# First expert layer: a shorter lead of gate products used up at two places, routing in two parts, splits moved into the stage before

### What is the reference?

```python
logits = x @ router_w.T + expert_bias[None, :]
probs = jax.nn.sigmoid(logits)
top_w, top_idx = jax.lax.top_k(probs, 8)
top_w = top_w / (jnp.sum(top_w, axis=-1, keepdims=True) + 1e-09) * 2.5
combine = zeros((T, 160)).at[arange(T)[:, None], top_idx].set(top_w)
h1 = jax.nn.silu(jnp.einsum('th,eih->eti', x, w_gate))      # 128 -> 64 for each expert
h1w = h1 * combine.T[:, :, None]
routed = jnp.einsum('eti,ehi->th', h1w, w_down)             # 64 -> 128
shared = jax.nn.silu(x @ w_gate_shared.T) @ w_down_shared.T
return routed + shared
```

### What was edited?

The gate products run 12 steps ahead of the combine, not 16. Loads 9 and 15 bring only down weights: in their four steps there is no gate product, so the lead falls to 8 and then to 4. The routing's last part is done for the first 40 experts (a chunk) and then for the other 120; TensorE turns a chunk at a time and ScalarE copies it. The first weight loads, the clearing of `parts`, and the splits of the router and of the first two blocks of weights no longer wait for the cross attention's end. The normalised tiles are turned, split and multiplied by the router in halves. Eight transposes with no use (`keep_warm`) run ahead of them. The last block's down products are plain f32, with no split. The shared expert's gate product moves to step 2. The diff, cut:

```diff
+def keep_warm(k, pe, bank, times):
+    for _ in range(times):
+        pe.transpose(k.ps[:, bank, 0:P], k.ident[:], k.ident[:])
...
-    LEAD, LAG, EARLY = 16, 6, 3
-    LATE = 5
+    LEAD, LAG, EARLY = 12, 6, 2
+    LATE = 4
+    DOWNS_ONLY = (9, 15)
-    ROUTING_STEPS = 13
+    FIRST_CHUNK_STEPS, ROUTING_STEPS = 13, 19
+    DIRECT = BLOCKS - 1
...
+        def gate_block(n):
+            if n in DOWNS_ONLY:
+                return None
+            blk = n - sum(only < n for only in DOWNS_ONLY)
+            return blk if blk < BLOCKS else None
...
             def _(sp):
-                sp.wait_ge(k.x_done, tiles_added(LN_EXPERTS0))
+                sp.wait_ge(k.x_done, tiles_added(LN_CROSS0))
...
+                pool.memset(parts[:], 0.0).then_inc(s["parts_zero"], 1)
                 layernorm_pool(k, pool, LN_EXPERTS0)
                 k.recycle_semaphores(earlier)
-                pool.memset(parts[:], 0.0).then_inc(s["parts_zero"], 1)
+                pool.wait_ge(k.z_ready, tiles_to(LN_EXPERTS0))
                 weights_low(0)
+                weights_low(1)
...
+                def turn_parts(c):
+                    pe.wait_ge(s["step"], ROUTING_STEPS if c else FIRST_CHUNK_STEPS)
+                    if c:
+                        pe.wait_ge(s["hid_done"], 2 * c - 1)
+                    for t in range(NT):
+                        last = pe.transpose(parts_out(c)[:, t * P:(t + 1) * P], parts[:, t, c, :], k.ident_bf[:])
+                    last.then_inc(s["ptr"], 1)
...
+                def output_direct(w):
...
+                    pe.matmul(k.bank(YB), down(raw, w), hid[u % (R // 2)][:, w % 2, :], start=False, stop=(w == PAIRS - 1),
+                              skip_group_check=True).then_inc(s["y_units" if w < PAIRS - 1 else "y_all"], 1)
...
+                pe.wait_ge(k.x_done, tiles_added(LN_EXPERTS0))
+                keep_warm(k, pe, HB[0], 8)
                 for t in range(NT):
-                    last = transpose_normed(k, pe, LN_EXPERTS0, t, ps[:, TB, t * P:(t + 1) * P])
-                last.then_inc(s["zTr"], 1)
+                    last = transpose_normed(k, pe, LN_EXPERTS0, t, ps[:, TURNED[t // 2], t % 2 * P:(t % 2 + 1) * P])
+                    if t % 2:
+                        last.then_inc(s["zTr"], 1)
...
-                    if w == LEAD - EARLY:
-
-                        pe.wait_ge(s["step"], ROUTING_STEPS)
...
+                    if w in (LEAD - EARLY, LEAD + 2, LEAD + 2 + PER_BLOCK, LEAD + 2 + 2 * PER_BLOCK):
+                        turn_parts((w - LEAD + EARLY) // PER_BLOCK)
+                    if hidden_pair(w) is not None:
+                        hidden(w, hidden_pair(w))
                     if 0 <= w - LEAD < PAIRS and w % PER_BLOCK == 0:
                         combine((w - LEAD) // PER_BLOCK)
                     if w >= LEAD + LAG:
-                        output(w - LEAD - LAG)
+                        (output_direct if direct(w - LEAD - LAG) else output)(w - LEAD - LAG)
...
-                act.wait_ge(k.x_done, tiles_added(LN_EXPERTS0))
                 act.activation(rwh[:], k.router[:], ACT.Copy)
                 act.activation(wgsh[:], k.shared_gate[:], ACT.Copy).then_inc(s["w_split"], 1)
                 weights_high(0)
-                act.wait_ge(s["zTr"], 1)
-                act.activation(xh[:], k.bank(TB), ACT.Copy).then_inc(s["xh_ready"], 1)
+                weights_high(1)
+                for half in range(2):
+                    act.wait_ge(s["zTr"], half + 1)
+                    act.activation(xh[:, two_tiles(half)], ps[:, TURNED[half], 0:2 * P], ACT.Copy).then_inc(s["xh_ready"], 1)
...
-                layernorm_vector(k, v, LN_EXPERTS0, k.x)
                 v.wait_ge(s["w_split"], 1)
                 v.tensor_tensor(rwl[:], k.router[:], rwh[:].bitcast(F32), ALU.subtract)
                 v.tensor_tensor(wgsl[:], k.shared_gate[:], wgsh[:].bitcast(F32), ALU.subtract).then_inc(s["w_split"], 1)
+                layernorm_vector(k, v, LN_EXPERTS0, k.x)
...
+                for lo, hi in ((0, 1), (1, CHUNKS)):
...
+                    step(v.scalar_tensor_tensor(comb[:, :, columns_of], comb[:, :, columns_of], 2.5,
+                                                inv[:].unsqueeze(2).to_broadcast([P, NT, width]), ALU.mult, ALU.mult))
+                    src = comb
+                    for part in range(3):
+                        step(v.tensor_copy(part_of(part, m), by_span(src, m)))
+                        if part < 2:
+                            step(v.tensor_tensor(by_span(rest, m), by_span(src, m), part_of(part, m), ALU.subtract))
+                        src = rest
...
                 for blk in range(BLOCKS):
                     weigh(2 * blk)
                     weigh(2 * blk + 1)
-                    low(2 * blk)
+                    if blk < DIRECT:
+                        low(2 * blk)
```

More of the change, by code:

```diff
@@ L1364, in sb @@
             return k.sb(ctx, "f0_" + name, shape, dt)
+        act_h = [sb(f"act_h{r}", [P, 2, S]) for r in range(RA // 2)]
         xh, xl = sb("xh", [P, S], F32R), sb("xl", [P, S], F32R)
@@ L1375, in stage_experts_0 @@
         raw, wh, wl = ([sb(f"{n}{r}", [P, 2 * PER_BLOCK, P], dt) for r in range(WR)] for n, dt in (("raw", F32), ("wh", F32R), ("wl", F32R)))
-        act_h = [sb(f"act_h{r}", [P, 2, S]) for r in range(RA // 2)]
         hid = [sb(f"hid{r}", [P, 2, S]) for r in range(R // 2)]
@@ L1386, in stage_experts_0, with two_tiles, parts_out, hidden_pair @@
         residual_scalar, residual_tensor, residual_vector = add_transposed(k, s, LN_ATTENTION1, k.x, NT, yT, YB, CB[2:])
+        TURNED = (TB, CB[2])
+        def two_tiles(half):
+            return slice(half * 2 * P, (half + 1) * 2 * P)
         def logit_out(t):
             return ps[:, CB[t // 2], t % 2 * 256:t % 2 * 256 + NE0]
-        def parts_out(t):
-            return ps[:, CB[t // 2], :].bitcast(BF16).rearrange("p (t c n) -> p t c n", t=2, n=P)[:, t % 2, :, :]
+        def parts_out(c):
+            return ps[:, CB[0], :].bitcast(BF16)[:, 0:S]
+        def gate_block(n):
[3 more added lines that the diff above has]
+            return blk if blk < BLOCKS else None
+        def hidden_pair(w):
+            blk = gate_block(w // PER_BLOCK)
+            return None if blk is None else blk * PER_BLOCK + w % PER_BLOCK
         def halves(n):
-            return ([0] if n < BLOCKS else []) + ([1] if n >= LATE else [])
+            return ([0] if gate_block(n) is not None else []) + ([1] if n >= LATE else [])
         def columns(n):
@@ L1408, in experts, with gate_weight @@
             return d[name].rearrange("p (c j s) n -> p c s j n", j=PER_BLOCK, s=SLOTS)[:, blk // SLOTS, blk % SLOTS]
-        def weight(half, w):
+        def gate_weight(half, w):
             return half[(w // PER_BLOCK) % WR][:, w % PER_BLOCK, :]
@@ L1414, in down, with direct @@
             return half[(w // PER_BLOCK + LATE) % WR][:, PER_BLOCK + w % PER_BLOCK, :]
+        def direct(w):
+            return w >= DIRECT * PER_BLOCK
         STEPS = PAIRS + LEAD + LAG
@@ L1428, in _ @@
                         sp.dma_start(raw[n % WR][:, half * PER_BLOCK:(half + 1) * PER_BLOCK, :],
-                                     experts(("expert_gates", "expert_downs")[half], n - LATE * half)).then_inc(s[f"block_in{n % WR}"], 16)
+                                     experts(("expert_gates", "expert_downs")[half], n - LATE if half else gate_block(n))).then_inc(s[f"block_in{n % WR}"], 16)
             @block.gpsimd
@@ L1441, in low @@
                     pool.tensor_tensor(hl[u % (R // 2)][:], hid[u % (R // 2)][:], hh[u % (R // 2)][:].bitcast(F32), ALU.subtract).then_inc(s["hl_odd"], 1)
+                pool.memset(parts[:], 0.0).then_inc(s["parts_zero"], 1)
                 layernorm_pool(k, pool, LN_EXPERTS0)
                 k.recycle_semaphores(earlier)
-                pool.memset(parts[:], 0.0).then_inc(s["parts_zero"], 1)
+                pool.wait_ge(k.z_ready, tiles_to(LN_EXPERTS0))
                 weights_low(0)
+                weights_low(1)
                 for w in range(STEPS):
-                    if w % PER_BLOCK == 0 and w // PER_BLOCK + 1 < LOADS:
+                    if w and w % PER_BLOCK == 0 and w // PER_BLOCK + 1 < LOADS - 1:
                         weights_low(w // PER_BLOCK + 1)
                     i = w - LEAD
-                    if 0 <= i < PAIRS and i % PER_BLOCK == PER_BLOCK - 1:
+                    if 0 <= i < PAIRS and i % PER_BLOCK == PER_BLOCK - 1 and not direct(i):
                         low(i // 2)
@@ L1455, in _, with hidden @@
             def _(pe):
-                def hidden(w):
+                def hidden(w, p):
                     if w % PER_BLOCK == 0:
                         pe.wait_ge(s["low_out"], w // PER_BLOCK + 1)
-                    if w >= len(HB):
-                        pe.wait_ge(s["act_done"], w - len(HB) + 1)
```

(94 more changed lines are left out.)

### Where does the old version spend its time?

One profiled execution on the slowest core, in us unless ns is written; L12 is line 12 of the kernel. 1 busy time (PEld: TensorE's weight loads), 2 busy tenths in 40 slices (PEclk: granted clock), 3 DMA queues, 4 the chain that ended last, 5 costly groups with the idle time before them and its releaser, 6 DMA issues.

```text
span 443.5 us, 6401 instructions; the slowest of 8 cores (436.1 to 443.5 us)
## 1 busy us (share of the span) xinstructions
PE 353.1 (80%) x2115; PEld 253.0 (57%) x2115; DVE 294.0 (66%) x685; ACT 274.0 (62%) x544; POOL 250.7 (57%) x293
## 2 busy tenths in 40 slices
PE   0398688999879577797999999998728677577896
PEld 0277575666546345574677777775415455345785
DVE  6667867777632396666655556659487886464796
ACT  3377577777732153589788888876215788345572
POOL 3588467667540432245877787769742445394063
PEclk9998969999989798599999999999956999989699
DMA  7430000000000001143332233110060000000000
GB/s 167 90 76 2 1 0 1 2 0 2 1 1 1 1 0 57 39 122 92 96 96 65 79 95 97 47 47 25 0 254 31 1 1 2 0 0 1 2 2 13
DMA packets 28578, 17.86 MB, mean 40 GB/s; under 512 B 3640, under 2 KB 27648, under 8 KB 28544
## 3 DMA queue, kind: packets, MB, share of 16 engines
q1 hardware_dynamic: 28544, 17.44, 14.0%
HBM read 17.30 MB, written 0.13 MB: 39 GB/s over the span
## 4 chain that ended last, share of the span: by engine, by line
PE 52%; DVE 18%; POOL 13%; issue 8%; ACT 6%; DMA 1%; POOLq 0%; DVEq 0%; ACTq 0%
PE ps L278 10%; PE ps L280 9%; PE ps L279 9%; PE ps L966 4%; PE ps L939 4%; DVE ln_out L345 4%; POOL f_hl L1441 3%; PE ps L949 3%; POOL f_wl L1436 3%; POOL a_prob L1704 2%; POOL f_wl L217 2%; PE ps L903 2%; DVE f_val L2116 2%; PE ps L1877 1%; POOL ln_rstd L352 1%
## 5 line engine op out<-in xcount | busy, mean ns | idle before, releaser
L1436 POOL TENSOR_TENSOR f_wl<-f_raw,f_wh 128x1024 fp32r<-128x1024 f32 (+1 forms) x25 | 53.5, 2141 | 17.2 <-ACT f_wh L1525 17.2
L1441 POOL TENSOR_TENSOR f_hl<-f_hid,f_hh 128x1024 fp32r<-128x1024 f32 x20 | 49.1, 2453 | 21.6 <-ACT f_hh L1532 21.5
L1557 ACT ACTIVATE f_act_h<-ps 128x512 f32<-128x512 f32 x80 | 47.2, 607 | 18.9 <-PE ps L280 18.6
L1572 DVE TENSOR_TENSOR f_hid<-f_act_h,ps 128x1024 f32<-128x1024 f32 x40 | 47.0, 1216 | 11.2 <-PE ps L1470 11.2
L547 POOL TENSOR_SCALAR a_prob<-a_prob,a_rsum 128x130 f32<-128x130 f32 (+1 forms) x64 | 33.6, 542 | 32.4 <-DVE a_rsum L809 32.4
L1576 DVE TENSOR_TENSOR f_hl<-f_hid,f_hh 128x1024 fp32r<-128x1024 f32 x20 | 29.5, 1474 | 32.6 <-ACT f_hh L1532 32.6
L278 PE MATMUL ps<-f_xh,f_wh 128*128 128x512 f32 (+1 forms) x112 | 44.4, 396 | 3.0 <-POOL f_wl L1436 2.6
L1532 ACT ACTIVATE f_hh<-f_hid 128x1024 fp32r<-128x1024 f32 x40 | 42.7, 1067 | 5.5 <-DVE f_hid L1572 5.3
L279 PE MATMUL ps<-f_xh,f_wl 128*128 128x512 f32 (+1 forms) x112 | 41.8, 374 | 0.0
L280 PE MATMUL ps<-f_xl,f_wh 128*128 128x512 f32 (+1 forms) x112 | 41.6, 371 | 0.0
L662 ACT ACTIVATE a_prob<-a_prob,a_nmax 128x130 f32<-128x130 f32 (+3 forms) x64 | 35.4, 555 | 7.9 <-DVE a_nmax L797 7.9
(11 more groups left out here) (354 smaller groups left out, 978.4 us busy)
## 6 DMA issues: line engine op xcount, KB each, us to landing
f_raw<-in_expert_gates SPq DMA_DIRECT2D x20, 256.0 KB, 3.0
f_raw<-in_expert_downs SPq DMA_DIRECT2D x20, 256.0 KB, 3.3
f_dense<-in_dense_pairs SPq DMA_DIRECT2D x4, 768.0 KB, 7.7
a_qn<-in_L_attn_w_q SPq DMA_DIRECT2D x1, 512.0 KB, 5.3
a_kn<-in_L_attn_w_kv SPq DMA_DIRECT2D x1, 512.0 KB, 8.2
a_vv<-in_L_attn_w_kv SPq DMA_DIRECT2D x1, 512.0 KB, 9.1
a_vv<-in_L_attn_w_out SPq DMA_DIRECT2D x1, 512.0 KB, 4.9
x_resid<-in_x SPq DMA_DIRECT2D x1, 256.0 KB, 3.6
```

The lines of the kernel that those rows point to most:

```text
L1436: pool.tensor_tensor(wl[n % WR][:, cols, :], raw[n % WR][:, cols, :], wh[n % WR][:, cols, :].bitcast(F32), ALU.subtract).then_inc(s["low_o ...
L1441: pool.tensor_tensor(hl[u % (R // 2)][:], hid[u % (R // 2)][:], hh[u % (R // 2)][:].bitcast(F32), ALU.subtract).then_inc(s["hl_odd"], 1)
L1557: act.activation(act_h[w % RA // 2][:, w % 2, :], k.bank(HB[w % len(HB)]), ACT.Silu).then_inc(s["act_done"], 1)
L1572: v.tensor_tensor(hid[u % (R // 2)][:], act_h[u % (RA // 2)][:], ps[:, first:first + 2, :], ALU.mult).then_inc(s["hid_done"], 1)
```

### How long did it take before?

| | |
|---|---|
| median of 3 runs | 444.92 us (442.78 to 445.27) |
| the profiled execution | 444.7 us, span of the slowest core (2) 443.5 us, all cores 436.1 to 443.5 us |
| busy share of the span | PE 80%, PEld 57%, DVE 66%, ACT 62%, POOL 57% |
| mean granted TensorE clock | 0.927 on core 2 |
| cross attention's last sum; first load of experts' weights | 173.7; 173.97 us |
| first gate product of an expert; last down product | 184.45; ends 320.6 us |
| 80 silu (L1557); 40 weigh (L1572) | 607 ns; 1216 ns each |
| 25 weight remainders on POOL (L1436); 20 hidden remainders on POOL (L1441) | 2141 ns; 2453 ns each |
| 20 hidden remainders on DVE (L1576); 40 high parts on ACT (L1532) | 1474 ns; 1067 ns each |

### What was predicted before the run?

TensorE's own work bounds 230 to 295 us, the stage's start holds it before, GpSimd and VectorE after. Start gain 8.5 us, net end gain 2 us: 444.9 - 8.5 - 2 = 434.4 us, range 430 to 439.5.

### Did it help?

The edit cost 0.86% of the run time.

The changed kernel takes 447.66 us (median of 5 runs, 447.12 to 448.43); the kernel before took 444.85 us in the same 5 rounds. The ratio is 1.0086, with a 95% interval of 1.0065 to 1.0106: slower by about 0.9% (0.6% by the quotient of the medians), where 434.4 us had been forecast. All eight cores of the profiled run end within 443.6 to 447.2 us (before: 436.1 to 443.5).

The account below looks back on a forecast made before the run.

Parts of the forecast that it names:

- two blocks of four steps that have only down products: Middle of the stage: the change makes two blocks there that lose about 1.7 us each.
- The start: Stage start: earlier splits, tiles in halves, warm clock; first `weigh` near 191.5, not 201.30 us; gain about 8.5 us.
- the second set of combine matmuls: Early in the stage: comes near 195 us, not 206, with four gate pairs fewer (2.8 us) done by then.
- The end: Stage end: 4.5 blocks behind TensorE's pace lose about 6.5 us; two remain; net gain, middle losses included, about 2 us.
- The plain f32 products of the last block: Last block, without a split: about 1 us more TensorE work, less GpSimd and VectorE work.
- a weight remainder that comes late: Ten blocks with short leads: each could lose over 1.3 us to a late split, about 448 us; chance of slower 0.03.

### Why was the prediction wrong?

**The cause.** The change was forecast to save 10.5 us, and the kernel became 2.8 us longer. What did it were the two blocks of four steps that have only down products. With them alone taken out, the kernel took 437.33 us where the change took 447.66 and the kernel before 444.24 to 444.85. The forecast charged them 1.7 us each, without saying from what; the nearest it gives is the difference of two paces at the end of the stage, 4.58 us a block on GpSimd against 3.2 us on TensorE. They cost about 6 us each. On core 4 from the combine matmuls at 229.0 us to those two blocks later at 245.3 us, 16.3 us went by for work of 9.8 us (13 products of 0.70 us and two sets of combine matmuls of 0.33 us); the rest beyond 0.3 us of usual slack is 6.2 us.

**What the step missed, first: the order of the splits.** GpSimd takes 2.42 us for the remainder of a pair of hidden units, and only then 3.29 us for the weights' remainder that the next gate product needs. In a full block of 6.1 us that chain fits, with 1.3 us to spare; in a block of about 3.1 us it does not, and TensorE stood still for 3.49 us. An average of busy times does not show it, as GpSimd idled 2.44 us just before: what it then waited for was ScalarE's high part of the hidden units. With ScalarE's and GpSimd's splits of the next weights made two steps earlier and nothing else changed, the stage from its first multiplication by the routing weights (`weigh`) on fell from 131.5 to 121.1 us. How much of that is GpSimd's order and how much ScalarE's is not shown.

**Second: the clock.** After the 3.49 us of idleness the granted clock was 0.50, and parts of products took 0.43 instead of 0.23 us for about 5.5 us. That is 1.2 and not 2.4 GHz. With 28 transposes of no use in each stall, and the stalls left as they were, the clock stayed at 1.00, the stretch from the first `weigh` on took 126.2 us, 5.3 us less, and the kernel 443.29 us. The Trainium skill, "TensorE: Matmul & The Clock Gate", section "HAM oscillation — how this bites in real kernels", describes this pattern, a wait inside a matmul loop after which the next products run cold; the runs here agree, with 5.3 us for two such waits. The forecast counted the clock only where it would be gained, at the start of the stage, and had no such term in the middle.

**The start.** Forecast: the first `weigh` 9.8 us earlier, a gain of 8.5 us after four pairs fewer were done. The mechanism was right and the first part nearly so: 8.8 us earlier (26.7 to 17.9 us into the stage), with the clock at 1.00 in place of 0.54 in the same window on the same core. But the second set of combine matmuls came 8.9 us earlier and not 11, and 1.9 us more were lost between it and step 28. At step 28 on core 4 the stage was 42.7 us old (before 43.8), with 4 more down products and one more set of combine matmuls done (3.1 us of work): a gain of 4.2 us, half of what was forecast. The start then feeds TensorE no better than before: between 183 us and step 28 it waited 4.1 us for VectorE's hidden units, GpSimd's remainders, silu and the copied routing; before, 3.5 us. Of the 4.1 us, 1.5 us are a wait that the kernel before did not have: TensorE turns the later chunks of the routing into a PSUM bank that VectorE must first have read. That is a price of the routing in parts, and the forecast had no term for it.

**The end.** That it ran at GpSimd's pace was right, and the saving nearly so. In the last 20 us of the stage on core 4 TensorE was idle for 4.3 us before and for 0.2 us after; without the two blocks it was 2.1 us, and without them and with the lead of 16 steps 3.1 us, so that the shorter lead and the two blocks each brought a part, and the rest of the change, in which the last block has no split, another. (The forecast's 6.5 us for this end come to 6.2 by its own figures, 4.5 blocks at 1.38 us.) That from the last silu to the last down product it took 24.0 us before and 9.2 us after is for the most part work that moved to the middle, not work that went. The plain f32 products of the last block took 3.45 us where split ones take 2.8, 0.7 us more; about 1 us was forecast.

**The sum.** Start 4.2 us gained, two places 12.3 us lost, plain products 0.7 us lost, and by what is left of the stage's 3.4 us the end gained 5.4 us. So of the 13.9 us between forecast and stage 8.9 us belong to the two places (12.3 against 3.4), 4.3 us to the start and 0.7 us to the end. The forecast named a weight remainder that comes late as the way to a slower kernel, at about 448 us and a chance of 0.08 for not faster, but spread it as 1.3 us over ten full blocks. That the time came close to 448 us is chance: full blocks behind the places ran at 6.1 us as before, once the clock was back, and the two short blocks alone paid.

### What carries over to other kernels?

When a step of a software pipeline loses half its work on the busiest engine, follow one buffer through the other engines' queues in that step; their pace does not tell whether the next operand is ready in time. The producer of the next operand should be issued ahead of work that is needed later. Price a stall of the matmul engine like these, of 3.5 us, with the half clock behind it as well, here 2.7 us on top of 3.5. Here 28 transposes of no use gave that part back, and a better order gave back 10.4 us of the 12.3 us of both stalls. Ask also what the blocks were to bring: with the better order they came to 121.1 us from the first `weigh` on, and without them it was 121.6 us.

### What did the runs show of the hardware?

A weight remainder on GpSimd (128x512) took 1.31 us where VectorE ran no remainder of its own beside it, and 2.23 us in the chain at the end of the stage, where it did; the 128x1024 one took 2.41 and 3.29 us. The long ones lie beside VectorE's subtraction of two SBUF tiles, which itself took 2.34 us there in the kernel before and 1.23 us with GpSimd idle; beside VectorE's multiplication by the routing weights, which reads one input from PSUM, a 128x1024 remainder on GpSimd took 2.42 us. The Trainium skill, "SBUF — State Buffer", section "SBUF: two separate sides", says that a VectorE operation with two inputs in SBUF and a GpSimd operation that reads SBUF exclude each other by a lock on a shared port pair. The durations agree with it, but no run here took the VectorE operation away.

Eight transposes of no use ahead of the first expert stage did not always keep the clock. In the changed kernel seven cores had their first gate product within 4.7 us, and core 7 only after 5.9 us, with a granted clock of 0.50 from 174 to 180 us after the same transposes; in the run with the earlier splits five of eight cores were late in this way, and three with the two blocks taken out. What tells these cores apart was not found.
